# The norms' rows on ScalarE's DMA queue, another order in the direct block, and an early U2 in the last quadrant

### What is the reference?

```python
xn = layernorm(x)                       # x: (4, 4096, 1024) fp32
q = rmsnorm((xn @ wq.T).reshape(B, L, 16, 64)) * q_norm_w
k = rmsnorm((xn @ wk.T).reshape(B, L, 4, 64)) * k_norm_w
v = (xn @ wv.T).reshape(B, L, 4, 64)    # k, v repeated over heads
attn = softmax(q @ k.T / 8 + alibi, window of 16 tokens back)
a = (attn @ v) @ wo.T
xr, xk = token-shift mixes of xn        # with mu_r, mu_k
f = sigmoid(xr @ W_r.T) * (square(relu(xk @ W_k.T)) @ W_v.T)
return x + a + f
```

### What was edited?

- The stores of the norms' rows and their broadcast loads go from SyncE's program to ScalarE's. The store is issued at the same steps (19 and 25); the wait for its landing and the loads stand two steps later (21 and 27), behind ScalarE's other work of these steps.
- The second half of the direct block goes through its four groups in another order. The weight quarter in ring slot 2 is done after group 5 (before: 7), that in slot 0 after 6 (before: 5), that in slot 5 after 7 (before: 6). VectorE copies the second half of the keys ahead of that of the values.
- For the very last output quadrant VectorE adds U2 to the output early (at the step of s=4) and the product at the end, and the store waits for VectorE; GpSimd's addition of this quadrant is left out.

```diff
-DIRECT = [(0, 0), (2, 0), (1, 1), (3, 1), (2, 0), (0, 0), (3, 1), (1, 1)]
+DIRECT = [(0, 0), (2, 0), (1, 1), (3, 1), (2, 0), (1, 1), (0, 0), (3, 1)]
 def seg_done(o):
-    return {0: 5, 2: 7, 5: 6}.get(o, 0) if o < SEG else o + 1
+    return {0: 6, 2: 5, 5: 7}.get(o, 0) if o < SEG else o + 1
...
 # SyncE: store_norms, load_k_norms, load_q_norms leave; last store
+                elif (t, j, m, n) == (NT - 1, J_O + 1, 0, 1):
+                    SY.wait_ge(v_last, 1)
...
-                    if k == 19:
-                        store_norms(t, 0)
-                        load_q_norms(t, 0)
-                        load_k_norms(t)
-                    if k == 25:
-                        store_norms(t, 1)
-                        load_q_norms(t, 1)
...
 # VectorE, evacuate
                     if s == 6:
                         V.wait_ge(t_seg, 6)
+                        V.tensor_copy(K3[:, :, HW:KW], psX[:, 0:512].rearrange("p (c t) -> p c t", c=2)).then_inc(v_c22, 1)
+                        V.wait_ge(t_seg, 7)
                         V.tensor_copy(VT3[:, 0, HW:KW], psX[:, 512:768]).then_inc(v_c21, 1)
                         V.tensor_copy(VT3[:, 1, HW:KW], psX[:, 768:1024]).then_inc(v_c12, 1)
-                        V.wait_ge(t_seg, 7)
-                        V.tensor_copy(K3[:, :, HW:KW], psX[:, 0:512].rearrange("p (c t) -> p c t", c=2)).then_inc(v_c22, 1)
...
+                    if bi == NB * NT - 1:          # s == 4
+                        dst = out_view(j, 0, 1)
+                        V.wait_ge(g_x, 8 * NT)
+                        V.tensor_tensor(dst, dst, U2V, op=ALU.add)
...
+                elif bi == NB * NT - 1:            # s == 6
+                    dst = out_view(j, 0, 1)
+                    V.tensor_tensor(dst, dst, B3, op=ALU.add).then_inc(v_last, 1)
...
 # ScalarE: the three functions as they were on SyncE (S for SY), without the wait in store_norms
+                    if k == 19:
+                        store_norms(t, 0)
+                    if k == 21:
+                        S.wait_ge(d_rr, 32 * t + 16)
+                        load_q_norms(t, 0)
+                        load_k_norms(t)
+                    if k == 25:
+                        store_norms(t, 1)
+                    if k == 27:
+                        S.wait_ge(d_rr, 32 * t + 32)
+                        load_q_norms(t, 1)
...
 # GpSimd
+                            if bi == NB * NT - 1 and (m, n) == (0, 1):
+                                break
```

More of the change, by code:

```diff
@@ L244, in build_program @@
         g_stage, g_x = sem("g_stage"), sem("g_x")
+        v_last = sem("v_last")
         def sync_program(SY):
@@ L285, in store_sum @@
                 SY.dma_start(out=sum_dram(j, i), in_=opnd(o)).then_inc(d_st[o % NRING], 16)
[L287 to L308, removed]
             def store_y(t, j, m, n):
@@ L993, in ln_std, with store_norms, load_k_norms, load_q_norms @@
                 S.activation(XK3[:, 1, :], XK3[:, 1, :], AF.Sqrt, bias=EPS_LN).then_inc(s_std, 1)
+            def store_norms(t, a):
+                S.wait_ge(v_rrows, 2 * t + a + 1)
+                S.dma_start(out=rr_dram[a].rearrange("g r t -> (g r) t"), in_=rows).then_inc(d_rr, 16)
+            def load_k_norms(t):
+                if t > 0:
+                    S.wait_ge(t_pv, NPAIR * t)
+                for c in range(2):
+                    for par in range(2):
+                        S.dma_start(out=KNORM[c][64 * par:64 * par + 64, :],
+                                     in_=rr_dram[0][c, 4 + par, :].unsqueeze(0).broadcast_to([64, TILE])
+                                     ).then_inc(d_kn, 16)
+            def load_q_norms(t, a):
+                for par in range(2):
+                    for hi in range(2):
+                        c = 2 * a + 4 * hi
+                        S.dma_start(out=R3[64 * par:64 * par + 64, c:c + 2, :],
+                                     in_=rr_dram[a][2 * hi:2 * hi + 2, 2 * a + par, :].unsqueeze(0).broadcast_to(
+                                         [64, 2, TILE])).then_inc(d_qn[a], 16)
             S.dma_start(out=XH3, in_=xin3[:, :, 0:HALO]).then_inc(d_xh, 16)
```

### Where does the old version spend its time?

How to read it: one execution, slowest core, us unless ns; L and a number is a source line. 1 busy time by engine, 2 the same in 40 slices (tenths; PEclk the granted TensorE clock), 3 DMA queues, 4 the chain that set the end, 5 groups by cost and what they waited for, 6 DMA issues and landing times.

```text
span 1210.1 us, 18556 instructions; the slowest of 8 cores (1196.7 to 1210.1 us)
## 1 busy us (share of the span) xinstructions
PE 1176.3 (97%) x6806; PEld 1000.9 (83%) x6806; DVE 637.3 (53%) x764; ACT 262.2 (22%) x365; POOL 133.1 (11%) x84
## 2 busy tenths in 40 slices
PE   4989989999999999999999999999999999999998
PEld 4878778887888888888888888888888888888887
DVE  5757567777851345565762154565565244534241
ACT  2012225320001224431001113542000112353100
POOL 0000000044220000003420000002422000000231
PEclk9999999999999999999999999999999999999999
DMA  6374784454774574454566476345466448446441
GB/s 178 126 258 130 179 250 160 149 210 147 229 240 157 151 247 139 122 193 139 169 180 242 140 209 191 123 129 199 143 192 185 137 135 257 141 128 202 141 139 53
DMA packets 73943, 206.85 MB, mean 171 GB/s; under 512 B 8960, under 2 KB 19712, under 8 KB 73856
## 3 DMA queue, kind: packets, MB, share of 16 engines
q1 hardware_dynamic: 72672, 205.61, 54.3%
q10 hardware_dynamic: 1184, 0.07, 0.1%
HBM read 172.09 MB, written 33.55 MB: 170 GB/s over the span
## 4 chain that ended last, share of the span: by engine, by line
PE 91%; DMA 4%; DVE 2%; SPq 1%; DVEq 1%; issue 1%; POOLq 0%; ACT 0%; ACTq 0%
PE psC L447 35%; PE psB L447 24%; PE psA L447 23%; PE psX L465 2%; PE psZ L487 2%; PE psY L475 2%; DMA rr<-p 1%; DMA rbuf<-rr 1%; PE psX L520 1%; PE psZ L493 1%; DVEq L860 1%; DMA xbuf<-xin 1%; SPq L306 1%; SPq L297 0%; DMA ring<-w_raw 0%
## 5 line engine op out<-in xcount | busy, mean ns | idle before, releaser
L447 PE MATMUL psC<-t,ring 128*128 128x256 f32 x2064 | 472.3, 382 | 9.6 <-DVE vtbuf L714 5.0
L447 PEld LDWEIGHTS psC<-t,ring 128*128 128x128 f32 x2064 | 391.5, 191 | 71.0 <-issue 18.6
L447 PE MATMUL psB<-t,ring 128*128 128x256 f32 x688 | 158.4, 384 | 0.0
L447 PEld LDWEIGHTS psB<-t,ring 128*128 128x128 f32 x688 | 130.6, 192 | 21.7 <-issue 4.0
L447 PE MATMUL psA<-xnbuf,ring 128*128 128x256 f32 x608 | 137.9, 380 | 0.0
L447 PEld LDWEIGHTS psA<-xnbuf,ring 128*128 128x128 f32 x608 | 114.6, 190 | 15.8 <-issue 0.7
L958 ACT COPY s1buf<-psA 128x512 f32<-128x512 f32 x43 | 25.2, 585 | 437.4 <-PE psA L447 348.2
L738 DVE TENSOR_TENSOR c22buf<-s1buf,psC 128x512 f32<-128x512 f32 x43 | 29.6, 688 | 143.6 <-PE psC L447 143.2
L1109 POOL TENSOR_TENSOR rbuf<-rbuf,xrbuf 128x512 f32<-128x512 f32 x8 | 10.1, 1266 | 861.0 <-DVE rbuf L731 861.0
L726 DVE TENSOR_TENSOR u2buf<-s1buf,psC 128x512 f32<-128x512 f32 x43 | 29.6, 688 | 133.8 <-PE psC L447 132.0
L447 PE MATMUL psB<-xnbuf,ring 128*128 128x256 f32 x304 | 68.7, 379 | 0.0
(11 more groups left out here) (183 smaller groups left out, 1230.2 us busy)
## 6 DMA issues: line engine op xcount, KB each, us to landing
ring<-w_raw SPq DMA_DIRECT2D x132, 512.0 KB, 4.2
ring<-w_sum SPq DMA_DIRECT2D x132, 512.0 KB, 4.0
w_sum<-ring SPq DMA_DIRECT2D x44, 512.0 KB, 4.4
rbuf<-rr SPq DMA_DIRECT2D x32, 256.0 KB, 6.9
xrbuf<-xin SPq DMA_DIRECT2D x16, 512.0 KB, 7.5
yout<-rbuf SPq DMA_DIRECT2D x32, 256.0 KB, 4.3
xbuf<-xin SPq DMA_DIRECT2D x6, 1024.0 KB, 9.0
aux<-w_raw SPq DMA_DIRECT2D x11, 512.0 KB, 6.2
```

Source lines behind the costliest of these rows:

```text
L447: mm = T.matmul(out, w[:, 256 * ch + 128 * co: 256 * ch + 128 * co + 128], mov[ch], start=(s in (0, 1, 4) and ch == 0 and co == 0), stop=( ...
```

### What were the times without the change?

| | before |
|---|---|
| median of 3 runs (lowest to highest) | 1209.53 us (1207.62 to 1288.01) |
| profiled execution, its own time | 1211.66 us |
| its span (slowest core; all cores 1196.7 to 1210.1) | 1210.1 us |
| TensorE (PE) busy | 1176.3 us, 97% |
| VectorE (DVE) busy | 637.3 us, 53% |
| ScalarE (ACT) busy | 262.2 us, 22% |
| GpSimd (POOL) busy | 133.1 us, 11% |
| chain that ended last | PE 91%, DMA 4%, DVE 2%, SyncE's queue 1% |
| PE busy, 330 to 910 us from the start | 580.0 of 580.0 us |

### What did the forecast say?

The prediction took TensorE to bound the kernel, without a gap after the first tile. Its terms, 6 + 6 + 1.3 - 3, took about 10 us off 1209.5: 1199 us, range 1191 to 1207.

### Faster or slower?

Change in run time: +0.84%.

The changed kernel is slower: its runs take 1.0084 times those of the kernel before (95% interval 1.0059 to 1.0109), about 10 us on 1208.93 us. Its four undisturbed runs lie between 1213.27 and 1222.97 us; in six more two to six cores ran at a lower granted clock, and they are in no comparison here.

What follows compares the result with a forecast made beforehand.

Steps and rivals of the forecast that it cites:

- the other order of the direct block: Gap behind the direct block, first tile: slot 2 freed two groups earlier covers VectorE's 7.00 us wait; 6 us off.
- the early U2: At the kernel's end: GpSimd's 1.26 us leaves the path; 1.3 us off.
- the charge for ScalarE: Eight issues before the s1buf copy, about 5.0 us: 0 to 1 us per later tile, about 2 in the first; 3 lost.
- 6 us back from the waits for a weight sum (2.2 us) and for the normed q (3.9 us) in the first tile: First-tile gaps behind SyncE's queue, worth about 10 us with slower segments; ScalarE's own queue wins back 6.
- a rival: ScalarE issues block 10 us every tile; late copy stalls TensorE, 28 us lost, near 1224 us; no chance of its own.

### Why was the prediction wrong?

The main cause of the slowdown: the norms' loads are issued in the program of an engine that TensorE waits for. With only the move to ScalarE made, the kernel took 1223.55 us against 1207.31; with the norms back on SyncE and the two other parts kept, 1199.82 us; with them on GpSimd, which has no other work in these steps, 1197.90 us (against 1207.69 there). The prediction was 1199 us (1191 to 1207), and the change measured 1.0084 times the kernel before, about 1219 us.

The two parts outside the norms were forecast rightly. The prediction took 6 us off for the other order of the direct block and 1.3 us for the early U2, 7.3 together; with only these two, which were not run apart, the kernel gained 7.5 us. The mechanism is the one named: ring slot 2 comes free two groups earlier, VectorE's wait for the weights falls from 7.00 to 1.41 us, and TensorE's 5.00 us wait and the slow segment behind it (5.38 us, now 3.69) are gone. From TensorE's last segment to the end it is 3.3 us instead of 4.7.

The step that failed was the charge for ScalarE: "eight transfers, by 2.50 us for four about 5.0, before the s1buf copy", hence 0 to 1 us in each later tile and 3 in all. With 6 us back elsewhere the move was to win 3 us; alone it cost 16.2. The mechanism was seen, but three things in it were wrong.

First, the price of an issue. It was read from SyncE's program and laid on ScalarE's. In the second tile of the kernel before, the four k loads took 2.94 us on SyncE, not far from the 2.50 that were assumed:

```profile
418.72 1.16 SPq L297 DMA_DIRECT2D ptbuf<-rr  x2
...
419.92 1.78 SPq L297 DMA_DIRECT2D p<-rr  x2
```

In the same tile of the changed kernel the eight loads took 8.8 us on ScalarE: 2.54 for the four q loads, as forecast, but 4.62 and 1.51 for the two pairs of k loads. The copy ended 9.5 us after the first of these issues (416.55 to 426.08) instead of the 5.6 that 5.0 and 0.59 make. So TensorE waited 2.45, 2.73, 2.90 and 1.27 us at this place in the four tiles of the slowest core, 9.35 us where 3 had been charged in all.

Second, no slow segment was charged behind these waits, though the prediction charged 1.9 us for each elsewhere. With the move alone the four segments behind the late copy took 5.38, 5.38, 6.66 and 5.38 us on the slowest core, where the one in the second tile took 3.72 before, about 8 us more together; in the changed kernel one of the four did (5.38 us, in the third tile).

Third, only the copy was followed. In ScalarE's program everything behind an issue, and every issue behind other work, moves. The second loads of q stand behind the squared relus: 442.24 instead of 437.78 in the second tile. With the first loads merely put behind the copy, the waits for s1buf at that step went, but the root of the second rows then started 5.7 us after its matmuls (424.26 against 418.52). In the mean of cores 0 to 3 TensorE then waited 8.7 us for q, against 5.6 in the changed kernel, and the kernel stayed at 1.0068 times the one before.

Another term, 6 us back from the waits for a weight sum (2.2 us) and for the normed q (3.9 us) in the first tile, did not come for the q: on the slowest core that wait rose to 7.8 us, with a slow segment of 5.87 us behind it. Counted back from when TensorE wants the q, the loads left 13.1 us ahead, with the norms back on SyncE 16.6; and from first issue to VectorE's start it took 18.0 us instead of 14.5. So about half of this wait is the late issue. Why the other half landed late was not tried; with the move alone the same stretch took 13.8 us and the wait was 1.06. The term was also taken from one core. In the kernel before, of the eight cores only the slowest had more than 0.2 us of the wait for q. With the norms on SyncE and the two other parts made it was 0.9 us on the slowest core and none on the seven others, so little was left there for the move to win.

The prediction named a rival: issues of 10 us in every tile, TensorE stalled about 5 us and a slow segment each time, 28 us lost, and 1224 us for the whole change. Its mechanism was right and its sizes too large: the issues took 7.1 to 9.0 us in the four tiles, the stalls were 1.27 to 2.90 us, and the whole change came to about 1219 us. That the move alone took 1223.55 us is a coincidence, as the 1224 had the gains of the other parts in it. The range, which ended at 1207, left out every loss.

The Trainium skill's page "DMA: Bandwidth & Descriptors", section "Issuing engines are not separate DMA queues", says that transfers started by different engines run on the same 16 DMA engines, and that a second issuer saves only the sequencer's time, which is usually small beside the transfer. The trace agrees so far as it shows: the q loads landed in a median of 8.2 us from ScalarE and 6.9 from SyncE, so the second queue brought no speed, and one issue took 0.62 us on ScalarE. What counted here was another thing, the sum of the issues: 8.8 us of them stood in front of a copy of 0.59 us.

### What carries over to other kernels?

Before transfers move to another engine's queue, list what stands behind each issue and behind each wait in that engine's program, and who waits for that; the time of the issues counts like arithmetic there. Price each form of transfer by its own row, on the engine that will issue it; where no such row exists yet, widen the range. A good issuer is one with nothing on the path in those steps, even if its transfers land no sooner.

### What did the runs show that was not expected?

The time to issue one and the same load depends on who issues it. These are the issues of two of the norms' forms, the q loads (rbuf) and half of the k loads (ptbuf), in ns (min/median/max), first in the changed kernel, then with the norms issued by GpSimd:

```profile
L994 ACTq DMA_DIRECT2D rbuf<-rr x32: 587/616/1766, 111.1 to 1028.8; - x32
...
L985 ACTq DMA_DIRECT2D ptbuf<-rr x8: 739/2024/2654, 113.9 to 1006.5; - x8
```

```profile
L1099 POOL DMA_DIRECT2D rbuf<-rr x32: 594/594/612, 109.5 to 1004.6; - x32
...
L1090 POOL DMA_DIRECT2D ptbuf<-rr x8: 536/548/563, 111.8 to 985.9; - x8
```

The ptbuf loads took 719 ns in the median on SyncE in the kernel before, 2024 on ScalarE and 548 on GpSimd. In the changed kernel SyncE issued two weight loads from 419.19 on, for 3.77 us, just as ScalarE issued the slow pair from 419.18; whether that is the cause was not tried. GpSimd's issues hardly spread.

Nor does a gap's length alone say what the segment behind it takes. In the changed kernel it took 3.69 us after a wait of 2.73; with the move alone, at the same place, it took 5.38 us after 2.55 and, in the last tile, after 2.30; in the kernel before one took 5.38 us after 2.24, in the first tile. The granted clock goes with it: 1.00 of full speed over the segment of 3.69 us, 0.68 over that of 5.38 from 425.04 and 0.55 over that of 6.66, means that lie between TensorE's two levels (1.2 and 2.4 GHz). Ahead of both the segment of 3.69 and that of 5.38 us TensorE did the same eight products of row sums (1.06 us) and then stood; why the clock fell behind one wait and not behind the other stays open here.
